# Scores beside weights times values, with mask, exponentials and normalisers moved to later steps

**Trace summary.** How to read it: one execution, slowest core, us unless ns; L and a number is a source line. 1 busy time by engine, 2 the same in 40 slices (tenths; PEclk the granted TensorE clock), 3 DMA queues, 4 the chain that set the end, 5 groups by cost and what they waited for, 6 DMA issues and landing times. The chain is left out here.

```text
span 1025.8 us, 25400 instructions
## 1 busy us (share of the span) xinstructions
PE 972.4 (95%) x8061; PEld 817.1 (80%) x8061; DVE 774.8 (76%) x2974; ACT 613.0 (60%) x1915; POOL 420.1 (41%) x788
## 2 busy tenths in 40 slices
PE   5899999998999999999999999999999997999996
PEld 3577878887878788878887888788878886889895
DVE  5776686868686868686868686868686868688885
ACT  4265665666566657565656565657565657565553
POOL 3433353434353534343434353434343533144445
PEclk9899999999999999999999999999999999899999
DMA  9000000000000000000000000000000002010101
GB/s 329 20 2 4 5 2 2 3 2 5 2 3 2 6 2 3 1 6 2 3 1 6 2 3 2 5 2 3 2 5 2 2 2 93 1 41 20 41 20 42
DMA packets 15404, 17.86 MB, mean 17 GB/s; under 512 B 2892, under 2 KB 14181, under 8 KB 15256
## 3 DMA queue, kind: packets, MB, share of 16 engines
q1 hardware_dynamic: 14552, 13.88, 4.1%
q10 hardware_dynamic: 704, 2.17, 0.5%
HBM read 11.74 MB, written 4.19 MB: 16 GB/s over the span
## 5 line engine op out<-in xcount | busy, mean ns | idle before, releaser
L1212 POOL TENSOR_SCALAR s<-s,neg_em,inv 128x256 f32<-128x256 f32 x512 | 278.4, 559 | 0.1
L863 ACT ACTIVATE s<-s,neg_m 128x256 f32<-128x256 f32 x512 | 252.3, 494 | 0.0
L1209 POOL TENSOR_TENSOR r<-em,inv 128x12 f32<-128x12 f32 x128 | 26.8, 210 | 447.8 <-DVE inv L1044 447.8
L1027 DVE CUSTOM_DVE_ANT_0 s<-ps_s,masks 128x256 f32<-128x256 f32 x512 | 186.6, 421 | 21.5 <-issue 21.5
L1094 DVE COPY pt<-ps_row 128x512 f32<-128x512 f32 x128 | 87.6, 684 | 80.0 <-PE ps_row L612 79.9
L667 PE MATMUL ps_row<-pt,v 128*64 128x128 f32 (+1 forms) x1536 | 139.4, 316 | 7.9 <-ACT pt L890 7.4
L667 PEld LDWEIGHTS ps_row<-pt,v 128*64 128x64 f32 x1536 | 91.4, 136 | 59.5 <-issue 28.9
L906 ACT ACTIVATE em<-neg_m 128x4 f32<-128x4 f32 x128 | 26.4, 206 | 161.6 <-DVE neg_m L1032 160.6
L863 ACT ACTIVATION_READ_ACCUMULATOR s<-s,neg_m 128x1 f32 x512 | 95.6, 187 | 0.0
L1097 DVE TENSOR_TENSOR ot_lo<-ps_row,ot_hi 128x256 fp32r<-128x256 f32 x128 | 53.7, 420 | 54.2 <-ACT ot_hi L884 53.7
L612 PE MATMUL ps_pt<-ident,s 128*128 128x128 f32 x512 | 83.1, 285 | 10.3 <-issue 10.1
(11 more groups left out here) (264 smaller groups left out, 2539.0 us busy)
## 6 DMA issues: line engine op xcount, KB each, us to landing
x_res<-in_x SPq DMA_DIRECT2D x8, 512.0 KB, 10.3
out<-f_y SPq DMA_DIRECT2D x16, 256.0 KB, 2.1
raw_k<-in_wk ACTq DMA_DIRECT2D x1, 1024.0 KB, 7.9
raw_v<-in_wv SPq DMA_DIRECT2D x1, 1024.0 KB, 9.9
raw_q<-in_wq ACTq DMA_DIRECT2D x1, 1024.0 KB, 11.4
raw_o<-in_wo SPq DMA_DIRECT2D x1, 1024.0 KB, 10.4
f_int_gate<-in_w_gate SPq DMA_DIRECT2D x1, 768.0 KB, 4.9
f_int_up<-in_w_up SPq DMA_DIRECT2D x1, 768.0 KB, 6.7
```

The costliest lines, as they stand in the source:

```text
L863: last = nc.scalar.activation(s[:, slot, u, :], s[:, slot, u, :], ACT.Exp, bias=neg_m[:, slot, u:u + 1], accum_out=total[:, slot, u:u + 1])
L1027: nc.vector.tensor_tensor_reduce(out=s[:, slot, u, :], in0=ps_s[h][:, tile * WIN:(tile + 1) * WIN], in1=masks[:, MASK_AT[2 * st.cp + tile] ...
L1212: last = nc.gpsimd.tensor_scalar(s[:, slot, u, :], s[:, slot, u, :], neg_em[:, slot, u:u + 1], inv[:, slot, u:u + 1], ALU.add, ALU.mult)
```

**Old kernel.**

| what | value |
|---|---|
| time, median of 3 runs | 1025.86 us (1024.87 to 1026.67) |
| profiled execution: time, span | 1027.54 us, 1025.8 us |
| granted TensorE clock over the span | 0.989 of full |
| TensorE (PE) busy | 972.4 us, 95% |
| VectorE (DVE) busy | 774.8 us, 76% |
| ScalarE (ACT) busy | 613.0 us, 60% |
| GpSimd (POOL) busy | 420.1 us, 41% |
| exponentials, one of 512 | 494 ns, and 187 ns for its sum |
| mask and maximum, one of 512 | 421 ns |
| GpSimd's product for r (L1209), one of 128 | 210 ns |
| GpSimd's scaling (L1212), one of 512 | 559 ns |

**Task.**

```python
def attention(x, Wq, bq, Wk, bk, Wv, bv, Wo, bo):
    Q = (x @ Wq + bq).reshape(B, N, 16, 64).transpose(0, 2, 1, 3)   # K, V likewise
    scores = jnp.einsum('bhid,bhjd->bhij', Q, K)
    band = jnp.abs(idx[None, :] - idx[:, None]) <= 64
    attn = softmax(jnp.where(band[None, None], scores, 0.0), axis=-1)
    return (attn @ V).transpose(0, 2, 1, 3).reshape(B, N, 1024) @ Wo + bo
...
x = x + layernorm(attention(layernorm(x), ...))
x = x + layernorm(ffn(layernorm(x), w_gate, w_up, w_down))   # silu(gate) * up, 768 hidden
```

**Patch.** TensorE makes the scores of a pair after the values piece, next to weights times values. VectorE's mask of a pair moves to the start of the next step, and its normalisers come two steps later instead of one. ScalarE's exponentials move to the next step, behind the high parts of queries and keys (ahead of everything in step 4 of a chunk). The scratch for the value sums (`diag`) gets an address of its own in `ot`'s memory instead of `v`'s. The split of the values in four pieces is the same before and after.

```diff
--- before.py
+++ after.py
@@ -436,6 +436,7 @@
         s = sb("s", [P, SLOTS, 4, WIN])
         pt = sb("pt", [P, 2, 4 * P])
         ot = hi_lo("ot", [P, PAIRS, CHUNK])
+        diag_at = nc.sbuf_base - 4 * (PAIRS - 4) * CHUNK
         r, rt = keep["r"], keep["rt"]
         y = sb("y", [P, 2, E])
         m = sb("m", [P, SLOTS, 4])
@@ -474,7 +475,7 @@
         bo_row, last_row = keep["bo_row"][:, :], keep["last_row"][:, :]
         xsum_cols = {part: keep["xsum", part][:, :, :].rearrange("p k b -> p (k b)") for part in ("hi", "lo")}
         DIAG = BATCH * PAIRS * GROWS
-        diag = v[:, 3, VH:VH + DIAG]
+        diag = nc.alloc_sbuf_tensor_at("diag", [P, DIAG], F32, offset=diag_at)[:, :]
         diag_part = {part: ot[part][:, PAIRS - 2:PAIRS, :].rearrange("p c t -> p (c t)")[:, 0:DIAG] for part in ("hi", "lo")}
 
 
@@ -779,7 +780,6 @@
                     transpose_weights(behind)
                 if full:
                     projections(st, True)
-                    scores(st)
                 else:
                     last_output_projection(kk)
                 if full and st.p in X_AT:
@@ -798,6 +798,8 @@
                     turn_sums(TURN_AT.index(kk))
                 if in_first(i) and kk == G_AT:
                     make_g()
+                if full:
+                    scores(st)
                 if reached(behind.k, 0) and (full or kk < LAG):
                     weights_times_values(behind)
 
@@ -868,11 +870,20 @@
                 act.wait_ge(misc_mm, misc_x(c, half))
                 nc.scalar.copy(xnt["hi"][:, cp, half, :], ps_misc[:, 0:XW]).then_inc(xnt_hi, 1)
 
+            def exponentials_of(masked_now):
+                slot = masked_now.pos % SLOTS
+                act.wait_ge(neg_m_done, masked_now.k + 1)
+                nc.scalar.activation(em[:, slot, :], neg_m[:, slot, :], ACT.Exp).then_inc(em_done, 1)
+                exponentials(masked_now).then_inc(exp_done, 1)
+
             def step(i, kk, full=True):
-                st, behind, out = Step(i, kk), Step(i, kk - LAG), Step(i, kk - LAG - 1)
+                st, masked_now, behind, out = Step(i, kk), Step(i, kk - 1), Step(i, kk - LAG), Step(i, kk - LAG - 1)
                 late = reached(behind.k, 0) and (full or kk < LAG)
+                has_masked = reached(masked_now.k, 0) and (full or kk == 0)
                 n = first_item(st.p)
-                if full and st.p == WO_AT and reached(st.c, 1):
+                early = full and st.p == WO_AT and reached(st.c, 1)
+                if early:
+                    exponentials_of(masked_now)
                     act.wait_ge(misc_mm, misc_wo(st.c))
                     if reached(st.c, 2):
                         act.wait_ge(x1_done, st.c - 1)
@@ -888,11 +899,6 @@
                     if reached(behind.k, 1):
                         act.wait_ge(pv_mm, behind.k)
                     nc.scalar.copy(pt[:, 0, :], ps_pt[0][:, :]).then_inc(pt_a, 1)
-                if full and st.p in X_AT:
-                    x_hi(st.c + 1, 1 - st.cp, X_AT.index(st.p))
-                if full and st.p == RT_AT and reached(st.c, 1):
-                    act.wait_ge(misc_mm, misc_rt(st.c))
-                    nc.scalar.copy(rt[:, :], ps_misc[0:GR, 0:CHUNK]).then_inc(rt_hi, 1)
                 if full:
 
                     act.wait_ge(proj_mm, item_count(st.c, n))
@@ -901,10 +907,13 @@
                     p = (st.p + 1) % PAIRS
                     to_hi(q["hi"][:, (st.pos + 1) % 2, :], item_bank(n)[:, 0:CHUNK], bq[:, p:p + 1])
                     keys_hi(item_bank(n), p, st.cp if st.p < PAIRS - 1 else 1 - st.cp).then_inc(hi_done, 1)
-                    slot = st.pos % SLOTS
-                    act.wait_ge(neg_m_done, st.k + 1)
-                    nc.scalar.activation(em[:, slot, :], neg_m[:, slot, :], ACT.Exp).then_inc(em_done, 1)
-                    exponentials(st).then_inc(exp_done, 1)
+                if full and st.p in X_AT:
+                    x_hi(st.c + 1, 1 - st.cp, X_AT.index(st.p))
+                if full and st.p == RT_AT and reached(st.c, 1):
+                    act.wait_ge(misc_mm, misc_rt(st.c))
+                    nc.scalar.copy(rt[:, :], ps_misc[0:GR, 0:CHUNK]).then_inc(rt_hi, 1)
+                if has_masked and not early:
+                    exponentials_of(masked_now)
                 if in_first(i) and kk == 0:
 
                     for b in range(BATCH):
@@ -1080,12 +1089,18 @@
                 last.then_inc(y_norm, 1)
 
             def step(i, kk, full=True):
-                st, behind, out = Step(i, kk), Step(i, kk - LAG), Step(i, kk - LAG - 1)
+                st, masked_now, behind, out = Step(i, kk), Step(i, kk - 1), Step(i, kk - LAG), Step(i, kk - LAG - 1)
                 late = reached(behind.k, 0) and (full or kk < LAG)
                 n = first_item(st.p)
                 if full and st.p == WO_AT:
                     dve.wait_ge(misc_mm, misc_x(st.c + 1, 1))
                     normalise_x(st.c + 2)
+                if reached(masked_now.k, 0) and (full or kk == 0):
+                    if kk == 1:
+                        dve.wait_ge(edge_first, 16 * (i + 1))
+                    if kk == PAIRS + 1:
+                        dve.wait_ge(edge_last, 16 * (i + 1))
+                    mask(masked_now)
                 if late:
 
                     dve.wait_ge(pt_mm, 2 * behind.k + 2)
@@ -1096,25 +1111,20 @@
                     dve.wait_ge(ot_hi, out.k + 1)
                     nc.vector.tensor_tensor(ot["lo"][:, out.p, :], ps_o[:, 0:CHUNK],
                                             ot["hi"][:, out.p, :].bitcast(F32), ALU.subtract).then_inc(ot_lo, 1)
-                before = Step(i, kk - 1)
-                if reached(before.k, 0) and (full or kk == 0):
-                    normalisers(before)
+                ready = Step(i, kk - 2)
+                if reached(ready.k, 0) and (full or kk < 2):
+                    normalisers(ready)
                 if full:
-                    if kk == 0:
-                        dve.wait_ge(edge_first, 16 * (i + 1))
-                    if kk == PAIRS:
-                        dve.wait_ge(edge_last, 16 * (i + 1))
-                    mask(st)
-                    if st.p in X_AT:
-                        x_lo(st.c + 1, 1 - st.cp, X_AT.index(st.p))
-                    if st.p == RT_AT and reached(st.c, 1):
-                        rt_low(st.c, ps_misc)
-
                     dve.wait_ge(hi_done, qk_count(st.k + 1))
                     p = (st.p + 1) % PAIRS
                     to_lo(q["lo"][:, (st.pos + 1) % 2, :], item_bank(n)[:, 0:CHUNK], bq[:, p:p + 1],
                           q["hi"][:, (st.pos + 1) % 2, :])
                     keys_lo(item_bank(n), p, st.cp if st.p < PAIRS - 1 else 1 - st.cp).then_inc(lo_done, 1)
+                    if st.p in X_AT:
+                        x_lo(st.c + 1, 1 - st.cp, X_AT.index(st.p))
+                    if st.p == RT_AT and reached(st.c, 1):
+                        rt_low(st.c, ps_misc)
+
                     for m_, what in enumerate(ITEMS[st.p][1:], n + 1):
                         dve.wait_ge(proj_mm, item_count(st.c, m_))
                         if reached(st.c, 1):
```

**Effect.** Run time went up by 3.7%.

The changed kernel took 1064.36 us (1063.18 to 1065.71, 4 runs) against 1026.26 us of the kernel before on the same chip: 1.0374 times as long, 95% interval 1.0355 to 1.0392. It is slower by 38 us, as the direction of the forecast said, but the time lies above its range.

What follows compares the result with a forecast made beforehand. The prediction took TensorE to set the pace in attention, which fills most of the span, with a tighter loop added through GpSimd's scaling. It summed 1025.9 - 21 + 20 + 9 = 1034 us, range 1012 to 1050.

Steps and rivals of the forecast that it cites:

- the waits that it named: Attention: TensorE's next transposition waits for GpSimd's scaling, 20 us; in step 7 VectorE waits for GpSimd's y power, 6 us.
- the chain over the power for y: Step 7: y power behind GpSimd's scaling delays VectorE's next mask over a microsecond; TensorE loses 0.4 us per chunk, 6 us.
- the gain on TensorE: Attention: fewer changes of matmul form, 16 us, and fewer small stalls behind late evacuations, about 5 us; 21 us saved.
- the start and drained end: Drained end of attention: 3 us lost; the prediction's text names no cost for the start.
- The loop in the short steps: Attention: transposition, normalisers and scaling keep steps at about 5.0 us or more; four short stretches per chunk lose 1.25 us, 20 us.
- a change of matmul form: Attention steps with a values piece: placing it beside the projections saves about 0.25 us in each of 64 pieces, 16 us.
- small waits: Attention: small stalls of TensorE behind late evacuations vanish, saving about 5 us.
- The opposite outcome that the prediction named: Attention: GpSimd keeps up, most of the 21 us stay, time about 1010 us; chance of faster 0.32.

**Why the direction was right and the size too small.**

**The main cause.** The changed kernel takes 38 us longer (1064.4 against 1026.3 us) because GpSimd scales the weights too late for TensorE's next transposition. VectorE computes the normalisers that release the scaling only behind its mask and behind the copy of the transposition of the same step. With the normalisers alone moved directly behind the mask, the kernel took 1009.4 us, 55 us less, and TensorE's wait for the scaling, 38 us from 140 to 800 us, was gone.

The forecast of 8 us slower was right in its direction and in the waits that it named. It failed in three terms of its sum: the chain over the power for y (6 us forecast), the gain on TensorE (21 us) and the start and drained end (3 us) were each off by 9 to 11 us, all to the same side.

**The loop in the short steps: right in mechanism and size.** The prediction put the loop from transposition over copy, normalisers and scaling to the next transposition at about 5.0 us, and the loss in four short stretches per chunk (steps 5, 1, 2 and 4) at 1.25 us, 20 us in all. After the change those stretches took 4.95, 5.01, 5.01 and 5.24 to 5.34 us. By the medians that is 2.7 us per pass of the program's loop (two chunks), against the 2.5 us of the forecast. The sum fits better than its parts: step 2 lost 0.5 to 0.6 us instead of 0.3 us, step 5 no more than 0.15 us. Why step 2 is longer than the loop's 5.0 us was not followed up.

**The chain over GpSimd's power for y: seen, but mis-sized, the first step that failed.** GpSimd computes this power (the reciprocal root of a layer norm's variance, for the chunk before) ahead of scaling pair 6. The prediction said that VectorE would wait for it in step 7 and mask over a microsecond late, and counted only 0.4 us per chunk, 0.8 us per pass, as a delay of TensorE. VectorE's wait was 1.57 us, and the step that follows, step 0, became longer by 0.62 us, and by 1.82 us behind a loop boundary: 2.44 us per pass, with the gain forecast for this step already used up in it. With the power computed one pair earlier, and nothing else changed, the kernel took 1049.5 us, 15 us less. What was missed is that the mask is now the first piece of the chain in its step, so VectorE's lateness goes on to GpSimd and TensorE, and that at a loop boundary VectorE's own gap (its mask began at 674.62 us after its last work had ended at 672.22 us) stands in the same chain once VectorE comes to the boundary late. With the power earlier, VectorE began its mask before TensorE's transposition (455.29 against 456.27 us), and the step behind it took 6.10 us at full clock. In the changed kernel itself the clock does not explain the 8.06 us: the two steps behind a boundary in which it fell to 0.79 took 8.32 and 8.11 us, the four at full clock behind such a gap 7.89 to 8.29 us.

**The gain on TensorE: real, but half as large, the second step that failed.** The prediction took a change of matmul form out of each step with a values piece, at 0.25 us, and 5 us of small waits, 21 us together or 2.6 us per pass. The steps 3, 6 and 7 got shorter by 0.2 to 0.36 us (0.05 us at the loop boundary): 1.4 us per pass. Step 0, the fourth with a piece, did not, since the late scaling hid it there. And the small waits gave nothing: the 13 of them that the kernel before had from 140 to 800 us, 6.2 us together, all lay in step 5, as here in the one from 580.18 to 585.03 us (idle time and what ended it in brackets), and the other two, 0.4 us, in step 1, a short step too:

```profile
584.01 1.09 PE L667 MATMUL ps_row<-pt,v 128*64 128x256 f32 x12 [0.41 <-ACT pt L890]
```

Step 5 is one of the short steps whose length the new loop sets. It went from 4.86 to 5.00 us with this wait to 5.01 us without it. The forecast took the loop's loss from lengths that held the waits, and took their end as a gain besides. Only with the normalisers moved ahead did step 5 give them back, at 4.38 us.

The size of the form change by itself was nearly right. With the late scaling mended, putting the scores back ahead of x's and r's transpositions and the values piece cost 0.22 us in each step with a values piece alone, 0.14 us in step 0 and 0.12 to 0.15 us per step that has only x's or r's transposition, 15 us in all. The rows show where the time sits. Before the change, TensorE's timeline in step 6 (start us, us) reads

```profile
588.17 0.28 PE L632 MATMUL ps_s<-key_hi,q_lo 64*128 64x256 f32 x2
588.37 0.73 PE L581 MATMUL ps_proj<-wv_hi,xnt_hi 128*128 128x512 f32 x2
588.95 0.62 PE L581 MATMUL ps_proj<-wv_lo,xnt_hi 128*128 128x512 f32 x2
```

and after it

```profile
610.97 0.40 PE L573 MATMUL ps_proj<-xnt_hi,wk_lo 128*128 128x256 f32 x2
611.21 0.62 PE L582 MATMUL ps_proj<-wv_hi,xnt_hi 128*128 128x512 f32 x2
611.67 0.62 PE L582 MATMUL ps_proj<-wv_lo,xnt_hi 128*128 128x512 f32 x2
```

The first pair of the piece takes 0.58 us behind the scores (64*128) and 0.46 us behind the projections, which have its form (128*128). In front of it, the last pair of scores takes 0.20 us instead of the 0.12 us of the pairs ahead of it. That is 0.20 us, about the saving of the step. The Trainium skill, TensorEngine Tiling (Array Packing), section "Tiling Modes", says that changing the tiling mode drains TensorE; these rows agree with 0.20 us per piece. That it is the drain, and not another cost of the first matmul behind the scores, was not tried apart.

**The start and the drained end: too small, the third step that failed.** The prediction gave them 3 us. The first eight pairs cost 5.8 us and the end another 6 us, about 12 us. At the start TensorE has two new waits, ahead of the scores and ahead of its first transposition, because the mask and the scaling come later:

```profile
60.39 0.38 PE L633 MATMUL ps_s<-key_hi,q_hi 64*128 64x256 f32 x2 [1.20 <-DVE m L1036]
63.55 1.09 PE L613 MATMUL ps_pt<-ident,s 128*128 128x128 f32 x4 [2.18 <-POOL s L1222]
```

Its granted clock from 60 to 70 us was 0.66, where the kernel before had 1.00. With the normalisers ahead, 4.4 of the 5.8 us stayed, so most of the start's cost does not come from the late normalisers. Some of it is the clock: with the power earlier as well, which has no work yet at the start, the clock there was 0.83 and the cost 1.9 us. The end is the late scaling again: from the transposition of pair 120 to the first matmul of the feed-forward stage the changed kernel took 65.5 us against 59.6 us before, and 59.7 us with the normalisers ahead.

**The sum.** The forecast was 20 us for the loop, 6 us for the power, 3 us for start and end, and 21 us of gain: 8 us slower. Measured over the seven undisturbed passes, the loop cost 7 x 2.72 = 19 us and the chain of the power 7 x 2.44 = 17 us, and the gain was 7 x 1.38 = 10 us; start and end (with the eighth pass, which is cut there) cost 12 us: 38 us slower.

**The opposite outcome that the prediction named**, that GpSimd would keep up and the time be about 1010 us, is what the kernel does once the normalisers stand ahead of the copy: 1009.4 us, 1.7% below the kernel before. That the figure agrees is in part chance: from pair 8 to pair 120 this kernel is 22.5 us faster than the one before, and the start takes 4.4 us back. The later mask and exponentials were no loss in themselves: with them in their later place, both other costs mended and the scores in their old place, the kernel took 1024.4 us against 1026.0 us before. The Trainium skill, Perfetto Trace Analysis, section "Identifying Performance Opportunities", says that one gap repeated on the engine that should be saturated can mean too few buffers; here the gap repeated 63 times, and a new order of VectorE's list with the same buffers removed it.

**What to carry to other kernels.**

When a stage is moved one step later, write down the chain from one wait of the pacing engine to its next, with every instruction that the in-order engines put between, and compare that length with the shortest step, not with the mean one: slack in long steps does not help short ones. Small waits that vanish in a step which a new loop then sets are no gain; a step's time is the longest of its chains, and a term belongs to only one of them. The piece that releases another engine belongs ahead of pieces that nobody waits for soon; here three short instructions moved ahead of two longer ones turned 3.7% slower into 1.7% faster. Where an engine serves two customers in a fixed order, look at both after a move: the power for y had not been touched, but what stood ahead of it had.

**What the runs showed of the hardware.**

TensorE stood still for about 2 us at each boundary of the program's loop: 10.1 us in 6 times in the kernel before, 13.0 us in 6 times in the changed one. VectorE had such a gap too in the changed kernel, 2.36 us from 672.22 to 674.58 us. (Its row names TensorE's transposition as what ended the gap, but by the program the mask waits only for a transposition two steps older.) In the kernel before, the step behind a boundary took 6.24 us, no more than elsewhere; in the changed kernel VectorE's gap lay in the chain to the scaling, and that step took 8.06 us against 6.86 us elsewhere.

TensorE's granted clock can fall behind such a boundary. After 1.9 to 2.5 us without a matmul, its clock dropped to the lower of the two levels (1.2 instead of 2.4 GHz) for some 3 us, and pairs of 128x256 matmuls started 0.42 us apart instead of 0.24 us. It cost about 1.5 us where TensorE set the pace. This happened in that step at none of six boundaries in the kernel before (gaps of 1.4 to 2.0 us), at two of six in the changed kernel, at three with the normalisers ahead, at five with the power earlier, at three with both and at two with both and the scores put back. Gaps of the same length, up to 2.45 us, also passed at full clock, and no run shows what decides. In the changed kernel it fell once more in the step after, which took 6.25 us instead of 5.01 us.
